# One-tile padding of sorted edges and stage borders without preparations in a two-layer graph network

**Profile.** One profiled execution on the slowest core, in us unless ns is written; L12 is line 12 of the kernel. 1 busy time (PEld: TensorE's weight loads), 2 busy tenths in 40 slices (PEclk: granted clock), 3 DMA queues, 4 the chain that ended last, 5 costly groups with the idle time before them and its releaser, 6 DMA issues. The chain is left out here.

```text
span 5606.1 us, 91664 instructions
## 1 busy us (share of the span) xinstructions
PE 4836.9 (86%) x23609; PEld 3397.5 (61%) x23609; DVE 3989.4 (71%) x9004; ACT 1992.6 (36%) x7015; POOL 2675.1 (48%) x2795
## 2 busy tenths in 40 slices
PE   9999968888888869999996888888888788878897
PEld 4444445666666547777774666666666566666654
DVE  4888875444444445555558998989999899989843
ACT  7211110000000024444443555544555454545534
POOL 0000037777777610000006777777777777777700
PEclk9999989999999989999997998999999989999998
DMA  3322257777777731111114555555555555555713
GB/s 141 120 103 102 102 177 230 227 230 230 228 226 231 208 89 58 57 61 53 61 45 120 138 137 138 138 136 137 138 138 135 137 138 138 138 137 136 127 46 146
DMA packets 328656, 767.47 MB, mean 137 GB/s; under 512 B 64588, under 2 KB 138076, under 8 KB 321820
## 3 DMA queue, kind: packets, MB, share of 16 engines
q0 software_dynamic: 163168, 497.60, 33.0%
q1 hardware_dynamic: 130348, 174.25, 11.0%
q10 hardware_dynamic: 34704, 90.53, 4.2%
HBM read 643.30 MB, written 118.83 MB: 136 GB/s over the span
## 5 line engine op out<-in xcount | busy, mean ns | idle before, releaser
L1196 POOL DMA_INDIRECT rowsE<-gat_rows,stageE x1856 | 1784.9, 962 | 574.0 <-issue 489.3
L693 POOL DMA_INDIRECT rowsB<-rel_rows,stageB x926 | 886.3, 957 | 1101.0 <-ACT stageB L676 781.7
L1387 PE MATMUL p_sE<-rowsE,hotE 128*128 128x260 f32 x3712 | 988.0, 425 | 0.0
L1255 ACT ACTIVATE rowsE<-rowsE,weightE 128x65 f32<-128x65 f32 x3712 | 915.5, 335 | 6.1 <-issue 0.9
L1387 PEld LDWEIGHTS p_sE<-rowsE,hotE 128*128 128x128 f32 x3712 | 765.0, 211 | 133.6
L811 PE MATMUL p_sumB<-rowsB,hotB 128*128 128x256 f32 x1852 | 576.9, 393 | 199.4 <-DMA rowsB<-rel_rows,stageB 140.7
L1405 PE MATMUL p_eE<-ident,rowsE 128*8 128x128 f32 x3712 | 495.0, 292 | 277.5 <-DMA rowsE<-gat_rows,stageE 277.1
L562 PE MATMUL p_oA<-acc,hTA 128*128 128x512 f32 x1568 | 686.4, 594 | 0.0
L794 DVE TENSOR_TENSOR acc<-acc,p_sumB 128x513 f32 x463 | 319.6, 690 | 513.7 <-PE p_sumB L812 509.8
L1405 PEld LDWEIGHTS p_eE<-ident,rowsE 128*8 128x8 f32 x3712 | 342.0, 95 | 409.7 <-DMA rowsE<-gat_rows,stageE 319.0
L812 PE MATMUL p_sumB<-rowsB,hotB 128*128 128x257 f32 x1852 | 557.2, 383 | 0.0
(11 more groups left out here) (201 smaller groups left out, 6447.9 us busy)
## 6 DMA issues: line engine op xcount, KB each, us to landing
placeE<-local_rows SPq DMA_DIRECT2D x464, 128.0 KB
rel_rows<-acc ACTq DMA_DIRECT2D x49, 1024.0 KB, 3.9
rowsE<-gat_rows,stageE POOLq DMA_INDIRECT x1856
rowsB<-rel_rows,stageB POOLq DMA_INDIRECT x926, 3.8
gat_rows<-tableC ACTq DMA_DIRECT2D x98, 134.0 KB, 1.9
xinA<-in_x SPq DMA_DIRECT2D x49, 256.0 KB, 2.6
turned_rows<-hTA SPq DMA_DIRECT2D x49, 256.0 KB, 4.2
in_order<-turned_rows SPq DMA_DIRECT2D x49, 256.0 KB, 4.6
```

The source lines that it names most:

```text
L693: nc.gpsimd.indirect_dma_start(out=rows[u][j][:, 0:D], out_offset=None, in_=g["rel_rows"], in_offset=bass.IndirectOffsetOnAxis(ap=stage[:, ...
L1196: nc.gpsimd.indirect_dma_start(out=rows[u5][:, t], out_offset=None, in_=g["gat_rows"], in_offset=bass.IndirectOffsetOnAxis(ap=stage[:, u5, ...
L1255: S.activation(at, at, ACT.Copy, scale=weight[:, v, j, H + h:H + h + 1]).then_inc(s_msg_act, 1)
L1387: m = T.matmul(p_s[:, i, 0:TW], hot[:, v, i * SG + j], rows[w][:, i * SG + j, 0:TW], start=(j == 0), stop=(j == SG - 1))
```

**Old kernel.**

| what | value |
|---|---|
| time, median of 3 runs | 5612.07 us (5610.82 to 5624.29) |
| the profiled execution's own time | 5607.84 us |
| its span | 5606.1 us |
| PE / DVE / ACT / POOL busy | 86% / 71% / 36% / 48% |
| first gather stage, gathers (L693) | 926, 886.3 us on POOL |
| second gather stage, gathers (L1196) | 1856, 1784.9 us on POOL |
| sums of the second gather stage (L1387) | 988.0 us on PE |
| additions of the first gather stage (L794) | 463, 319.6 us on DVE |

**Reference program.**

```python
# layer 0: relational sums
h_all = einsum('nd,rdf->nrf', x, rel_W) + rel_b        # 4 relations
agg = segment_sum(h_all[src, edge_type], dst) / max(deg, 1)
x1 = layer_norm(x + x @ self_W + self_b + agg)
out = layer_norm(x1 + gelu(x1 @ W1 + b1) @ W2 + b2)
# layer 1: attention, once from src to dst and once from dst to src
h = einsum('nd,dhc->nhc', x, W)                        # 4 heads of 64
a_s, a_d = sum(h * att_src, -1), sum(h * att_dst, -1)
e = leaky_relu(a_s[src] + a_d[dst], 0.2)
alpha = exp(e - segment_max(e, dst)[dst]) / segment_sum(exp(...), dst)[dst]
gat = segment_sum(alpha * h[src], dst) + bias
out = relu(batch_norm(concat(fwd, bwd) @ W_fuse + b_fuse))
```

**Patch.** Every block of targets is padded to a multiple of 128 edges instead of 256, so there are 878 tiles for each direction (880 with the last batch filled) and 220 batches. A tile has a target block and a sum of its own: the two tiles of a pair go to two PSUM buffers, and VectorE adds each. In the second gather stage the eight sums of a batch go through four PSUM banks in two halves, VectorE's additions of the first half come before its one-hot matrix, the score products take 128 columns instead of 256, block numbers are loaded ahead, and one of VectorE's four weighted tiles goes to ScalarE. The attention vectors are multiplied into the weights within the first gather stage; the node stage loads its vectors behind its first rows and keeps two of its tiles in other tiles' rings. The stage that split the target scores is gone; the second gather stage does this at its start, while its gathers begin.

```diff
-SG = 2
-SE = SG * P
-NG = (E + NB * (SE - 1)) // SE
-NTILE = NG * SG
+SE = P
+NTILE = (E + NB * (SE - 1)) // SE
...
-                gat_scores(nc, a, dict(locals()))
...
 # relational_edges, VectorE: step k (PR = 2 tiles, NPR = NTILE // PR)
-                    b = dve.value_load(group_block[0:1, 0, bass.ds(k - 1, 1)], min_val=0, max_val=NB - 1)
+                    blocks = [dve.value_load(tile_block[0:1, 0, q * PR + j:q * PR + j + 1], min_val=0, max_val=NB - 1) for j in range(PR)]
-                    V.tensor_tensor(at, at, p_sum[:, (u + 1) % RP, D - HD:D - HD + W1], ALU.add).then_inc(s_add, 1)
+                    for j, b in enumerate(blocks):
+                        dve.wait_ge(s_sum, q * PR + j + 1)
+                        dve.wait_ge(s_add, 1 + q * PR + j)
+                        at = acc[:, bass.ds(b * W1, W1)]
+                        V.tensor_tensor(at, at, p_sum[:, j, D - HD:D - HD + W1], ALU.add).then_inc(s_add, 1)
 # relational_edges, VectorE: steps OWN_AT to OWN_AT + 7
+                n = k - OWN_AT
+                if 0 <= n < 2 * KD:
+                    link(V.tensor_tensor(prod..., wg[:, c, :, 0:H * C], att[i]..., ALU.mult))
+                    link(V.tensor_reduce(wg[:, c, :, H * C + i * H:H * C + (i + 1) * H], prod..., AX.X, ALU.add))
 # relational_edges, TensorE
-                    m = T.matmul(p_sum[:, v, D:D - HD + W1], hot[:, v, j], rows[u][j][:, HD:W1], start=(j == 0), stop=(j == SG - 1))
-                m.then_inc(s_sum, 1)
+                    T.matmul(p_sum[:, j, D:D - HD + W1], hot[:, v, j], rows[u][j][:, HD:W1], start=True, stop=True).then_inc(s_sum, 1)
 # relational_nodes
-            for c in range(KD):
-                for i in range(2):
-                    link(V.tensor_tensor(prod..., wg[:, c, :, 0:H * C], att[:, i]..., ALU.mult))
-                    link(V.tensor_reduce(wg[:, c, :, at:at + H], prod..., AX.X, ALU.add))
-            pe.wait_ge(s_w, 16 * 10)
-            pe.wait_ge(s_wa, 1)
...
 # gat_edges
-    ADDS = [H, H, 1, 1]
+    BANKS = 4
+    ORDER = [0, 4, 1, 5, 2, 6, 3, 7]
+    ADDS = [H, H, 1, 1, 1, 1, 1, 1]
+    OWN = 3
+    SCALED = [4, 5, 6, 3, 7]
 # VectorE, step k: scores of k - 1, then
+                if live(k - 3, NBATCH):
+                    add_sums(k - 3, (u - 3) % R2, blocks, range(0, BANKS))
 # (one-hot matrix and weighted tiles of k - 2, factor), then
-                    gather_sums(k - 3, (u - 3) % R2, blocks)
+                    add_sums(k - 3, (u - 3) % R2, blocks, range(BANKS, TB))
 # TensorE, step k
+            def sums(q, v, w, some):
+                for n in some:
+                    ...
+                    if n >= BANKS:
+                        pe.wait_ge(s_add, q * EACH + PIECES + sum(ADDS[:n - BANKS + 1]))
+                    elif reused(q, 1):
+                        pe.wait_ge(s_add, (q - 1) * EACH + PIECES + sum(ADDS[:n + BANKS + 1]))
+                    T.matmul(p_s[:, n % BANKS, 0:TW], hot[:, v, t], rows[w][:, t, 0:TW], start=True, stop=True).then_inc(s_sum, 1)
+                for n in range(BANKS):
+                    if live(k - 3, NBATCH):
+                        sums(q, v, w, [n])
+                    load_block(k, BANKS + n)
 # (products of hotT and parts, 24 of 128 columns for 12 of 256)
+                for n in range(BANKS):
+                    if live(k - 3, NBATCH):
+                        sums(k - 3, (u - 3) % R2, (u - 3) % RING, [BANKS + n])
+                    load_block(k + 1, n)
 # (then, as before: scores of the gathered rows into p_e, p_c, p_w)
```

More of the change, by code:

```diff
@@ L234, in sort_and_project @@
         sign = sb(ctx, "sign", [P, 2])
[L235 to L236 removed]
+        pad_key = sb(ctx, "pad_key", [P, NB], I32)
+        pad_on = sb(ctx, "pad_on", [P, NB])
         xin = sb(ctx, "xinA", [P, 2, D])
@@ L596, in relational_edges @@
     RING, RP = 4, 2
+    PR = 2
+    NPR = NTILE // PR
     W1, HD = D + 1, D // 2
@@ L599, in relational_edges @@
         rel_idx, local, in_order = g["rel_idx"], g["local"], g["in_order"]
[L600 to L603, removed]
+        stage = sb(ctx, "stageB", [P, RING, PR], I32)
+        rows = [[sb(ctx, f"rowsB{i}{j}", [P, W1]) for j in range(PR)] for i in range(RING)]
+        hot = sb(ctx, "hotB", [P, RP, PR, P])
+        p_sum = ps(ctx, "p_sumB", [P, PR, 1024])
         p_zero = ps(ctx, "p_zeroB", [P, 2, 512])
@@ L620, in relational_edges @@
         s_rows = sems(ctx, " ".join(f"b_rows{i}" for i in range(RING)))
-        OWN_AT, OWN_EVERY = 56, 8
+        OWN_AT, OWN_EVERY = 52, 8
+        assert NTILE % PR == 0 and OWN_AT + (NB - 1) * OWN_EVERY + 2 <= NPR
         HALF = 24 * 512
@@ L652, in _ @@
             sp.wait_ge(s_strips, 64)
+            for d, t in enumerate("fb"):
+                cols = slice(d * H * C, (d + 1) * H * C)
+                for i, end in enumerate(("src", "dst")):
+                    sp.dma_start(att[i][:, cols], a[f"L1_gnn_att_{end}_{t}"].rearrange("h c -> (h c)").partition_broadcast(P)).then_inc(s_att, 16)
             def turned(n):
@@ L674, in step @@
                 if reused(k, RING):
-                    act.wait_ge(s_rows[u], r * (16 * SG))
-                nc.scalar.copy(stage[:, u], rel_idx[:, bass.ds(k * SG, SG)]).then_inc(s_stage, 1)
+                    act.wait_ge(s_rows[u], r * (16 * PR))
+                nc.scalar.copy(stage[:, u], rel_idx[:, bass.ds(k * PR, PR)]).then_inc(s_stage, 1)
                 if isinstance(k, int) and k == RING - 1:
@@ L689, in step @@
                 if reused(k, RING):
-                    pool.wait_ge(s_sum, k - (RING - 1))
+                    pool.wait_ge(s_sum, (k - RING) * PR + PR)
                     pool.nop(nofuse=True)
-                for j in range(SG):
+                for j in range(PR):
                     nc.gpsimd.indirect_dma_start(
@@ L805, in step @@
                 v = u % RP
[L806 to L811, removed]
-                    m = T.matmul(p_sum[:, v, D:D - HD + W1], hot[:, v, j], rows[u][j][:, HD:W1], start=(j == 0), stop=(j == SG - 1))
-                m.then_inc(s_sum, 1)
+                pe.wait_ge(s_hot, k * PR + PR)
+                pe.wait_ge(s_rows[u], r * (16 * PR) + 16 * PR)
+                for j in range(PR):
+                    if reused(k, 1):
+                        pe.wait_ge(s_add, 1 + (k - 1) * PR + j + 1)
+                    T.matmul(p_sum[:, j, D - HD:D], hot[:, v, j], rows[u][j][:, 0:HD], start=True, stop=True)
+                    T.matmul(p_sum[:, j, D:D - HD + W1], hot[:, v, j], rows[u][j][:, HD:W1], start=True, stop=True).then_inc(s_sum, 1)
                 n = (k - OWN_AT) // OWN_EVERY
@@ L872, in _ @@
         def _(sp):
[L873 to L879, removed]
             def step(k, u, r):
                 if reused(k, RING):
-                    sp.wait_ge(s_z, k - (RING - 1))
+                    sp.wait_ge(s_g, k - (RING - 1))
                 sp.dma_start(xin[:, u], x_rows(a["x"], k)).then_inc(s_in[u], 16)
                 sp.dma_start(y[:, u], x_rows(g["base_rows"], k)).then_inc(s_in[u], 16)
+                if isinstance(k, int) and k == 0:
+                    for n in ("ln1_w", "ln1_b"):
+                        sp.dma_start(rows[n][:], a["L0_gnn_" + n].partition_broadcast(P)).then_inc(s_ln1, 16)
+                if isinstance(k, int) and k == 1:
+                    sp.dma_start(b1[:], a["L0_gnn_b1"]).then_inc(s_w, 16)
+                    for n in ("b2", "ln2_w", "ln2_b"):
+                        sp.dma_start(rows[n][:], a["L0_gnn_" + n].partition_broadcast(P)).then_inc(s_w, 16)
             run_steps(sp, NB, RING, 0, step)
@@ L941, in step @@
                     own_a(V.tensor_scalar(y[:, u], y[:, u], rstd[:, 0:1], shift[:, 0:1], ALU.mult, ALU.add), k, 7)
+                    if isinstance(k, int) and k == 0:
+                        dve.wait_ge(s_ln1, 32)
                     V.tensor_tensor(y[:, u], y[:, u], rows["ln1_w"][:], ALU.mult).then_inc(s_y, 1)
@@ L944, in step @@
                     V.tensor_tensor(y[:, u], y[:, u], rows["ln1_b"][:], ALU.add).then_inc(s_y, 1)
+                    if isinstance(k, int) and k == 0:
+                        for i in range(2):
+                            for d in range(2):
+                                V.memset(table[:, i, d, 0:TW], 1.0).then_inc(s_set, 1)
+                                V.memset(table[:, i, d, TW:ROW], 0.0).then_inc(s_set, 1)
                 if live(k - 2, NB):
@@ L950, in step @@
                         dve.wait_ge(s_n3, q - 1)
+                    if isinstance(q, int) and q == 0:
+                        dve.wait_ge(s_w, 64)
                     own_b(V.tensor_tensor(z[:, v], p_f[:, v], rows["b2"][:], ALU.add), q, 1)
@@ L990, in step @@
                         act.wait_ge(s_tab[v], 16 * (q - v))
+                    if isinstance(q, int) and q == 0:
+                        act.wait_ge(s_set, 8)
                     for d in range(2):
@@ L1002, in step @@
                         act.wait_ge(s_t3, q)
```

(90 more changed lines are left out.)

207 lines of the change are left out of this document (70 added, 137 removed).

**After the run.** Slower: a run takes 4.3% more time than it did.

The changed kernel takes 5859.66 us (5858.44 to 5860.7), against 5615.73 us in the same comparison: 1.043 times the time before (95% interval 1.0415 to 1.0446), 244 us slower. The span of the profiled execution grew from 5606.1 to 5856.3 us, 250.2 us.

| stretch | before, us | after, us | difference |
|---|---|---|---|
| first gather stage, first to last tile sum | 1225.2 | 1297.5 | +72 |
| border to the node stage's first transposition | 32.4 | 10.8 | -22 |
| node stage, to its last product | 918.8 | 918.3 | 0 |
| border to the first gather of the next stage | 15.1 | 5.6 | -10 |
| second gather stage, first gather to last tile sum | 2374.6 | 2585.8 | +211 |

A forecast was written before the change was run, and what follows sets the result against it. The prediction took transfers to bound the first gather stage and VectorE the second. Savings of 62 and 5 us in these stages and 35 at the borders made about 102 us off: 5505 us, range 5430 to 5595.

The forecast's parts named there:

- First gather stage, 62 us off: In the first gather stage transfers set the pace: 926 gathers become 878, 48 times 1.29 us, about 62 us less.
- Second gather stage, VectorE 10.37 us a batch, the batch 10.7 us, 5 us off: In the second gather stage VectorE takes over as limit: 220 batches of 10.7 us, 2354 us against 2359.
- the loop from VectorE's additions over the sums to the scores: Slower case, second gather stage: the loop adds 1 us a batch, 11.4 us, stage 149 us longer; chance of slower 0.13.
- The 5665 us: Kernel time forecast for the slower case, with the second gather stage at 2508 us.
- The borders, 25 and 10 us off; the node stage unchanged: Around the node stage: preparations moved under the gathers return about 25 us before it and 10 after; the stage itself stays.

**Why the prediction was wrong.**

The prediction was 5505 us, from a sum of 102 us off; measured were 5859.66 us, 244 us slower than before. **The main cause is the loading and use of block numbers in registers by VectorE and TensorE, which the prediction put at nothing.** A block number for each tile instead of each pair doubles these loads, to eight a batch on each engine in the second gather stage and two a pair on VectorE in the first. On VectorE they show as gaps that no busy time counts, on TensorE as gaps and as products that take longer, and they made the sequences of both engines longer than the gathers that used to set the pace. With the loads of both engines replaced by constant blocks in the second gather stage the changed kernel took 5556.4 us, 303 less; with VectorE's replaced in the first gather stage it took 5723.99 us, 136 less. These runs take out the loads together with the addresses made from them, and also those that were there before the change, so 303 and 136 us are not the price of the added loads alone; the two edits together were not tried. How a load and its address share the cost is open for VectorE. For TensorE one run bears on it: with all loads kept, but 12 products with a register address instead of 24, its busy time fell from 10.84 to 9.44 us a batch, and with the loads and register addresses of both engines gone to 8.07, each at a granted clock of 0.99 or 1.00. About half of TensorE's part thus went with the products that use the address, loads or not.

- *First gather stage, 62 us off because the transfers are the limit and the second addition fits into VectorE's idle half.* The stage became 72 us longer, 1297.5 us instead of 1225.2. VectorE's busy share was the wrong measure: with one sum buffer for each tile of a pair, TensorE waits for an addition that comes behind one-hot matrices and register loads, a loop of 2.44 us, and the self-weight products of every eighth pair come on top, so that a pair took 2.84 us (352 gathers in 500 us) where the gathers alone had taken 2.58 before. From 1000 to 1900 us TensorE waited 146.4 us for these additions, and 8.1 us with VectorE's loads taken out. Without VectorE's loads the stage took 1163.5 us, 61.7 less than before: the term was right in size, and the loads took it and 72 us more. A third sum buffer, with the loads kept, gave back 51 us.
- *Second gather stage, VectorE 10.37 us a batch, the batch 10.7 us, 5 us off.* A batch took 11.58 us and the stage 211 us more. The additions were rightly priced: VectorE was busy 10.52 us. The step that failed is that VectorE's busy time plus 0.33 us would be the batch. Missing was VectorE's idle time of 1.05 us, most of it before two instructions that follow register loads, and the whole of TensorE, for which the sum had no term. The quarter of the weighted tiles that went to ScalarE, 0.30 us off in the sum, took 0.27 us of work from VectorE, but the two loads behind these tiles, hidden before, now left a gap of 0.28 us. TensorE went from 8.29 to 10.84 us busy a batch, since 24 products of 128 columns took 3.16 us where 12 of 256 had taken 1.47, and each sum stood behind a load of its own. With constant blocks the 24 products took 1.50 us: their columns were not the cost.
- *That the loop from VectorE's additions over the sums to the scores could slow the stage, at 11.4 us a batch.* A batch took 11.58 us, but that the number came near is luck: in the changed kernel's waits, 3400 to 5200 us, no sum of TensorE's is listed as waiting for an addition of VectorE's, and with the loads out on both engines, and every wait of that loop kept, a batch took 10.21 us. The loop did set the pace in some batches of another run, with TensorE's loads out and the additions narrowed. The 5665 us that went with it were 195 too low, mostly since the first gather stage was 134 us longer than the sum had it.
- *The borders, 25 and 10 us off; the node stage unchanged.* Measured were 22 and 10 us off, and 918.3 us instead of 918.8. This held.

Why no single relief showed the whole cause: the two queues were nearly equal. Without TensorE's loads alone the kernel took 5856.2 us, 3 less, since VectorE held the batch; without VectorE's alone 5762.67 us, 97 less, since TensorE held it at 11.1 us; shorter additions gave 70 us. Only with the loads of both out did the batch fall to 10.2 us, close to VectorE's own 10.1 us of work. Without either engine's loads VectorE was 99% busy, which is the state that the prediction took for granted.

The Trainium skill says in "Perfetto Trace Analysis", Sequencer Loop, that a sequencer reads one instruction after the other, hands the engine's own on to a queue and executes control instructions itself. The traces agree in so far as gaps stand where the program has loads (0.52 us before the maximum, 0.28 us before the factor) and both are gone with the loads of both engines out; that a register load is such a control instruction no run here shows.

**What to carry to other kernels.**

Before splitting a group to save padding, count for each engine what is done once for each group, register loads and waits included, and not only the busy time of the operations that are added. Two loads that hid behind an operation of 1.2 us left a gap of 0.5 us behind one of 0.5 us, so shortening an operation can bring out what stands behind it; look for gaps marked as "issue" in front of what follows it. When two queues are nearly equal, taking a cost from one of them shows little or nothing (3 and 97 us here, against 303 for both), so test the suspected cost on both at once.

**What the runs showed of the hardware.**

- A product of 128 columns with weights of 8 columns took 62 ns in a stream with fixed addresses (24 in 1.50 us) and 132 ns with addresses from registers (24 in 3.16 us). The Trainium skill, "TensorE: Matmul & The Clock Gate", Back-to-back issue gap, gives about 81 ns for a stream of weight loads and products of 128 columns; the runs lie on both sides of it.
- VectorE's busy time for the same instructions fell with fixed addresses and no loads, from 10.52 to 10.14 us a batch, though the durations of its instructions add up to nearly the same (11.13 and 11.04 us): they overlap more where no gap parts them.
- Less work for TensorE did not make it faster. With its loads out and the additions narrow it stood idle for 2.23 us before a batch's second sums, and over the next stretches the granted clock was 0.78 and then 0.63, between the two levels of 1.2 and 2.4 GHz; 16 score products took 2.97 us there and 1.91 us in other batches:

```profile
4407.40:4410.20 2.80, 2.70 (x8) 1.50 (x8) 2.60 (x8) 0.00 (x0) 2.08 (x3) 0.78 0.70 186
4410.20:4413.20 3.00, 3.00 (x18) 1.93 (x17) 1.72 (x8) 0.00 (x0) 2.39 (x3) 0.63 0.44 116
```
